# Conv taps read from PSUM, PSUM banks shared in rings, square sums by 32-column products, the FFN in the first rounds, and new engine orders

### What is the reference?

```python
# attention: 16 heads, Dk = Dv = 128
q, k, v = silu(conv4(xn @ q_w)), silu(conv4(xn @ k_w)), silu(conv4(xn @ v_w))   # causal, 4 taps per channel
gk   = -exp(A_log) * softplus(xn @ f_w1 @ f_w2 + dt_bias)
beta = sigmoid(xn @ b_w)
q, k = l2norm(q) * Dk ** -0.5, l2norm(k)
for t in range(512):                       # state S is (128, 128) per head
    S = S * exp(gk[t])[:, None]
    S = S + beta[t] * outer(k[t], v[t] - k[t] @ S)
    o[t] = q[t] @ S
o = rmsnorm(o) * o_norm_w * sigmoid(xn @ g_w1 @ g_w2 + g_b2)
attn = o @ o_w
# FFN, 256 -> 1024 -> 256, fwht = Walsh-Hadamard transform
h = fwht(xn * SU_ug)
h = silu(h @ W_gate.T * s_gate) * (h @ W_up.T * s_up)
ffn = fwht(h * SU_dp) @ W_down.T * s_down
out = x + attn + ffn
```

### What was edited?

VectorE's taps read the projection where TensorE left it in PSUM, and the raw copies go. One-bank tiles come from two rings, three banks for projections, sums and turned values, two for scores; a bank is taken again when the semaphore of its own reader says so. The sums of squares are four products with a 128x32 weight of ones and 320 columns of squares each, transposed on VectorE, in place of ten products with the squares as weights and 64 columns. The first score product joins level 0. The widening of the inverse and its last updates move from GpSimd and VectorE to ScalarE, as does the last step of the gate. The FFN runs in the first rounds with SBUF buffers of its own, loaded near the start, and every engine's order is one loop with offsets by pair.

```diff
+PJ_BANKS, SC_BANKS = (0, 1, 2), (3, 4)
+LEVEL_BANK, SCAN_BANK, OUT_BANK = 5, 6, 7
...
-    pj = ps[:, 0:1024]
-    sc = {l: bank(2 + (l + 1) % 2) for l in range(-1, LEVELS)}
-    sc_last_q = bank(2)
-    x_small, ru_small = bank(4), bank(5)
-    turned_keys = ps[:, 1024:1024 + PAIR * KH * P]
-    tt_p = [ps[:, 2048 + 512 * n:2304 + 512 * n] for n in range(PAIR)]
-    x_p = [ps[:, 2048 + 512 * n:2304 + 512 * n] for n in range(PAIR)]
-    ru_p = [ps[:, 2304 + 512 * n:2560 + 512 * n] for n in range(PAIR)]
-    fin_p = bank(7)[:, 0:D]
-    seq_a, seq_b = ps[:, 3072:3072 + PAIR * P], ps[:, 3328:3328 + PAIR * P]
...
+    level_bank = bank(LEVEL_BANK)
+    x_small, ru_small = level_bank[:, 0:BLK * Q], level_bank[:, BLK * Q:2 * BLK * Q]
+    in_half = level_bank.rearrange("p (c i) -> p c i", i=HALF)
+    seq_a, seq_b = bank(SCAN_BANK)[:, 0:PAIR * P], bank(SCAN_BANK)[:, PAIR * P:2 * PAIR * P]
+    fin_p = bank(OUT_BANK)[:, 0:D]
...
+            sp.dma_start(wa[0][:, :], io["rows_a"][0:P, :]).then_inc(sem["a_rows_loaded0"], 16)
+            sp.dma_start(wb[0][:, :], io["rows_b"][0:P, :]).then_inc(sem["b_rows_loaded0"], 16)
+            sp.dma_start(sb["d"][:, KT * INTER:2 * KT * INTER], io["w_gate"]).then_inc(sem["gate_loaded"], 16)
+            sp.dma_start(sb["d"][:, 0:KT * INTER], io["w_up"]).then_inc(sem["up_loaded"], 16)
+            sp.dma_start(wa[1][:, :], io["rows_a"][P:2 * P, :]).then_inc(sem["a_rows_loaded1"], 16)
+            sp.dma_start(w_down[:, :], io["w_down"]).then_inc(sem["down_loaded"], 16)
+            sp.dma_start(wb[1][:, :], io["rows_b"][P:2 * P, :]).then_inc(sem["b_rows_loaded1"], 16)
...
+            def take_pj(emptied, count):
+                n = len(pj_free)
+                if n >= len(PJ_BANKS):
+                    pe.wait_ge(*pj_free[n - len(PJ_BANKS)])
+                pj_free.append((sem[emptied], count))
+                return bank(PJ_BANKS[n % len(PJ_BANKS)])
...
+            def project_k(g, e, k):
+                if k == 0:
+                    rows_a(g)
+                    pj_at["k", g, e] = take_pj(f"k_taps{e}", HALO * (g + 1))
+                w_at = e * A_HEAD + A_K + P * k
+                last = pe.matmul(pj_at["k", g, e], wa[g % 2][:, w_at:w_at + P], xnT[:, k, :],
+                                 start=(k == 0), stop=(k == KT - 1))
+                if k == KT - 1:
+                    last.then_inc(sem["k_proj"], 1)
...
+            def sums_of_squares(g):
+
+                pe.wait_ge(sem["filled"], 3)
+                pe.wait_ge(sem["q_sq"], g + 1)
+                pe.wait_ge(sem["k_sq"], g + 1)
+                pj_at["ss", g] = take_pj("ss_turned", g + 1)
+                for n in range(NQ):
+                    last = pe.matmul(pj_at["ss", g][quad(n), 0:NORMS * Q], ones[:, :],
+                                     by_chunk(squares[:, :])[:, :, quad(n)], start=True, stop=True)
+                last.then_inc(sem["ss_ready"], 1)
...
-            def sums_of_squares(g):
-
-                take_pj()
-                pe.wait_ge(sem["q_sq"], g + 1)
-                pe.wait_ge(sem["k_sq"], g + 1)
-                for c in range(PAIR + BLK):
-                    last = pe.matmul(pj[:, c * WIDE:(c + 1) * WIDE], squares[:, c * P:(c + 1) * P], sb["ones"][:, :],
-                                     start=True, stop=True)
...
-                    act.activation(by_head(dst)[:, e, :], pj[:, SEQ * e + skip:SEQ * e + cols], ACT.Copy,
-                                   scale=taps[:, e * TAPS + HALO:e * TAPS + TAPS]).then_inc(sem[name + "_tap0"], 1)
-                act.activation(by_head(buf), by_head(pj)[:, :, 0:cols], ACT.Copy).then_inc(sem[name + "_raw"], 1)
-                act.wait_ge(sem[name + "_raw"], g + 1)
-                act.sem_inc(sem["pj_free"], 1)
...
+            def k_tap(g, e):
+                wait(act, sem["keys_turned"], PAIR * (g - 1))
+                wait(act, sem["k_sq"], g - 1)
+                act.wait_ge(sem["k_proj"], PAIR * g + e + 1)
+                act.activation(head_keys(k_s[g % 2], e), pj_at["k", g, e], ACT.Copy,
+                               scale=last_tap(wa[g % 2], A_KT, e)).then_inc(sem["k_tap0"], 1)
...
+            def blocks_out(g):
+
+                act.wait_ge(sem["r_zeroed"], g % 2 + 1)
+                wait(act, sem["u_ready"], NCH * (g - 1))
+                act.wait_ge(sem["r_updated"], SMALL * (g + 1))
+                for n in range(NQ):
+                    last = act.activation(spread(r_t[g % 2][:, :], n, n), in_blocks(r_q)[quad(n)], ACT.Copy)
+                last.then_inc(sem["r_spread"], 1)
...
+            def k_conv(g, n, e):
+
+                if n == 1:
+                    dve.wait_ge(sem["k_tap0"], PAIR * g + e + 1)
+                else:
+                    dve.wait_ge(sem[f"k_taps{e}"], HALO * g + n - 1)
+                to, at = head_keys(k_s[g % 2], e)[:, n:], A_KT + e * TAPS + HALO - n
+                dve.scalar_tensor_tensor(to, pj_at["k", g, e][:, 0:SEQ - n], wa[g % 2][:, at:at + 1], to, ALU.mult,
+                                         ALU.add).then_inc(sem[f"k_taps{e}"], 1)
...
-                        x = by_head(src)[:, e, pad - n + lost:pad - n + cols]
-                        at = e * TAPS + HALO - n
-                        dve.scalar_tensor_tensor(y, x, taps[:, at:at + 1], y, ALU.mult, ALU.add)\
-                           .then_inc(sem[name + "_taps"], 1)
...
+            def turn_sums(g):
+                dve.wait_ge(sem["ss_ready"], g + 1)
+                wait(dve, sem["ssk_step"], 2 * g)
+                dve.transpose(sums[:, :], pj_at["ss", g][:, 0:NORMS * Q]).then_inc(sem["ss_turned"], 1)
...
+            low_rank_b()
+            low_rank_f()
+            low_rank_g()
+            ffn_rotate()
+            ffn_gate_up(0)
+            ffn_gate_up(1)
+            ffn_gate_up(2)
+            ffn_gate_up(3)
+            ffn_gate_up(4)
+            ffn_gate_up(5)
+            for i in range(GROUPS + 4):
+                of_pair(scan_state, i - 3, 1)
+                of_pair(project_k, i - 1, 0, 0)
+                of_pair(x_product, i - 2, 2)
+                of_pair(project_k, i - 1, 0, 1)
+                of_pair(scan_u, i - 3, 1)
+                of_pair(scores, i - 2, 3)
+                of_pair(scan_out, i - 3, 1)
+                of_pair(project_k, i - 1, 1, 0)
+                of_pair(project_k, i - 1, 1, 1)
+                of_pair(r_product, i - 2, 2)
+                if i == 2:
+                    ffn_turn_back(0)
+                of_pair(scan_state, i - 3, 2)
+                of_pair(scores, i - 2, 4)
+                of_pair(project_q, i - 1)
+                of_pair(scan_u, i - 3, 2)
+                of_pair(x_product, i - 2, 3)
+                if i == 2:
+                    ffn_down(0)
+                of_pair(turn_o, i - 4)
+                of_pair(scan_out, i - 3, 2)
+                of_pair(r_product, i - 2, 3)
+                of_pair(scan_state, i - 3, 3)
+                of_pair(scores, i - 2, 5)
+                of_pair(scan_u, i - 3, 3)
+                of_pair(x_product, i - 2, 4)
+                of_pair(turn_v, i - 2, 0)
+                of_pair(project_v, i - 1, 0, 0)
+                of_pair(r_product, i - 2, 4)
+                if i == 2:
+                    ffn_turn_back(1)
+                if i == 1:
+                    ffn_gate_up(7)
+                of_pair(scan_out, i - 3, 3)
+                of_pair(half_scores, i - 2, 0)
+                of_pair(x_product, i - 2, 5)
+                of_pair(half_scores, i - 2, 1)
+                of_pair(r_product, i - 2, 5)
+                of_pair(turn_v, i - 2, 1)
+                of_pair(project_v, i - 1, 0, 1)
+                of_pair(sums_of_squares, i - 1)
+                of_pair(turn_half, i - 2)
+                of_pair(out_product, i - 4)
+                if i == 2:
+                    ffn_down(1)
+                of_pair(x_half, i - 2)
+                of_pair(scores, i - 1, 0)
+                of_pair(r_half, i - 2)
+                of_pair(turn_keys, i - 2, 0)
...
+            norm_weight()
+            ffn_mix_x()
+            ffn_y(0)
+            ffn_y(1)
+            ffn_y(2)
+            ffn_y(3)
+            ffn_mix_tiles(0)
+            ffn_y(4)
+            step_sizes()
+            ffn_mix_tiles(1)
+            ffn_y(5)
+            ffn_mix_tiles(2)
+            for i in range(GROUPS + 3):
+                of_pair(v_conv, i - 1, 1, 1)
+                of_pair(v_conv, i - 1, 2, 1)
+                of_pair(k_conv, i, 1, 0)
+                of_pair(v_conv, i - 1, 3, 1)
+                of_pair(next_state, i - 2, 1)
+                of_pair(k_conv, i, 2, 0)
+                of_pair(update_r, i - 1, 2)
+                of_pair(turn_r, i - 1, 3)
+                of_pair(right_side, i - 2, 2)
+                of_pair(level_masks, i - 1, 3)
+                of_pair(query_factors, i - 2)
+                if i == 0:
+                    ffn_y(6)
+                of_pair(k_conv, i, 3, 0)
```

(147 more changed lines are left out.)

1353 lines of the change are left out of this document (509 added, 844 removed).

### What did one profiled run look like?

The page is one execution under the profiler, slowest core; times in us unless marked ns, Lnnn a source line. Parts: engine busy times, 40 slices in busy tenths (PEclk is TensorE's granted clock), DMA queues, the critical chain, the costliest instruction groups (busy, mean ns, idle before and its releaser), DMA issues.

```text
span 534.5 us, 22537 instructions; the slowest of 8 cores (515.6 to 534.5 us)
## 1 busy us (share of the span) xinstructions
PE 430.4 (81%) x10136; PEld 341.5 (64%) x10136; DVE 268.5 (50%) x614; ACT 190.6 (36%) x358; POOL 268.0 (50%) x241
## 2 busy tenths in 40 slices
PE   1839768888788887897888887897898878986786
PEld 1415458567666686576765686676766777765675
DVE  4041565256533863277432953377525764349454
ACT  2271433425432263425342253424341532032221
POOL 3005645735554747556363746556582556667100
PEclk9777865977568965988577966987597856696799
DMA  8001010000300011000300021000100032000200
GB/s 230 6 20 62 5 54 2 3 2 4 102 2 2 3 42 64 2 2 4 103 3 1 4 64 42 2 2 4 53 2 2 4 119 94 21 6 4 80 2 10
DMA packets 5424, 16.52 MB, mean 31 GB/s; under 512 B 848, under 2 KB 1744, under 8 KB 4944
## 3 DMA queue, kind: packets, MB, share of 16 engines
q1 hardware_dynamic: 4464, 14.48, 8.4%
q10 hardware_dynamic: 864, 0.60, 0.4%
HBM read 14.94 MB, written 0.13 MB: 28 GB/s over the span
## 4 chain that ended last, share of the span: by engine, by line
PE 62%; ACT 13%; issue 13%; DVE 9%; POOL 2%; DMA 1%; ACTq 0%; DVEq 0%; POOLq 0%
PE ps L480 18%; PE ps L652 6%; PE ps L544 5%; PE ps L559 4%; PE ps L621 3%; PE ps L511 3%; PE ps L635 3%; PE ps L660 2%; PE ps L522 2%; PE ps L605 2%; DVE q L1226 2%; ACT k L932 2%; PE ps L687 2%; PE ps L588 2%; ACT level_matrices L934 2%
## 5 line engine op out<-in xcount | busy, mean ns | idle before, releaser
L366 POOL TENSOR_TENSOR kq<-kq,level_matrices 128x640 f32<-128x640 f32 x48 | 69.4, 1446 | 127.5 <-PE ps L511 104.6
L370 POOL TENSOR_TENSOR k<-k,level_matrices 128x512 f32<-128x512 f32 x48 | 62.4, 1300 | 0.0
L1226 DVE SCALAR_TENSOR_TENSOR k<-level_matrices,wa,k 128x511 f32<-128x511 f32 (+2 forms) x48 | 49.4, 1076 | 17.6 <-ACT level_matrices L934 17.6
L544 PE MATMUL ps<-t_q,level_matrices 32*32 32x16 f32 x2048 | 30.9, 197 | 28.3 <-DVE t_q L1307 19.7
L1226 DVE SCALAR_TENSOR_TENSOR v<-level_matrices,wb,v 128x511 f32<-128x511 f32 (+2 forms) x48 | 52.5, 1147 | 0.0
L544 PEld LDWEIGHTS ps<-t_q,level_matrices 32*32 32x32 f32 x2048 | 27.1, 130 | 32.9 <-DVE r_q L1313 15.5
L480 PE MATMUL ps<-xnT,wa 128*128 128x131 f32 (+1 forms) x128 | 42.8, 481 | 6.2 <-ACTq L936 3.5
L652 PE MATMUL ps<-ones,squares 128*128 128x64 f32 x160 | 33.4, 399 | 14.2 <-ACTq L986 7.5
L559 PE MATMUL ps<-r_q,level_matrices 32*32 32x16 f32 x2560 | 36.9, 196 | 9.6 <-ACT level_matrices L1045 5.0
L559 PEld LDWEIGHTS ps<-r_q,level_matrices 32*32 32x32 f32 x2560 | 32.3, 128 | 16.9 <-issue 8.6
L1313 DVE TENSOR_TENSOR r_q<-r_q,ps 128x128 f32<-128x128 f32 x40 | 11.5, 287 | 62.0 <-PE ps L559 60.1
(11 more groups left out here) (161 smaller groups left out, 883.9 us busy)
## 6 DMA issues: line engine op xcount, KB each, us to landing
wa<-in_rows_a SPq DMA_DIRECT2D x8, 652.0 KB, 6.9
wb<-in_rows_b SPq DMA_DIRECT2D x8, 392.0 KB, 4.4
wc<-in_o_w SPq DMA_DIRECT2D x8, 256.0 KB, 4.3
d<-in_w_gate SPq DMA_DIRECT2D x1, 1024.0 KB, 4.6
d<-in_w_up SPq DMA_DIRECT2D x1, 1024.0 KB, 8.0
level_matrices<-in_w_down SPq DMA_DIRECT2D x1, 1024.0 KB, 4.7
small<-in_small_w SPq DMA_DIRECT2D x1, 280.0 KB, 6.0
k_hat<-in_x SPq DMA_DIRECT2D x2, 128.0 KB, 2.9
```

Source lines behind the costliest of these rows:

```text
L366: pool.tensor_tensor(second, second, before[:, :, 0].unsqueeze(2).broadcast_to([P, n, run]), ALU.mult)\
L370: pool.tensor_tensor(first, first, keys_before.unsqueeze(3).broadcast_to([P, PAIR, SEQ >> l, run]), ALU.mult).then_inc(sem["scaled"], 1)
L544: last = pe.matmul(x_small[quad(n), QH * cc:QH * (cc + 1)], in_blocks(at_q[l])[quad(n), cc, :], halves(t[quad(n), cc, :], l, 0), start=Tru ...
L1226: dve.scalar_tensor_tensor(y, x, taps[:, at:at + 1], y, ALU.mult, ALU.add)\
```

### How long did it take before?

| | before |
|---|---|
| measured time | 534.7 us |
| profiled execution, span of its slowest core | 534.5 us |
| other cores' spans | 515.6 to 528.2 us |
| TensorE products busy | 430.4 us (81%) |
| VectorE busy | 268.5 us (50%) |
| GpSimd busy | 268.0 us (50%) |
| ScalarE busy | 190.6 us (36%) |
| mean granted TensorE clock, slowest core | 0.773 |

### What did the forecast say?

TensorE was taken to set the pace, busy 52.7 of 62 us a round. From 534.7 us, 38 us came off the rounds, while about 12 us saved at the end and 12 given back cancelled: 497 us, between 466 and 528 us.

### Did it help?

The edit saved 16.5% of the run time.

The kernel after takes 447.3 us (444.25 to 448.72), the kernel before 535.3 us beside it: a ratio of 0.8345, 95% interval 0.8301 to 0.8389. In some executions the cores of one die run slower than those of the other, whatever the kernel: the times here are medians of all executions, while ratios, mean spans and mean clocks leave those out.

A forecast was written before the change was run, and what follows sets the result against it.

The forecast's parts named there:

- 5.5 us off each of about seven steady rounds: Steady rounds: 3 us less for the sums of squares and 2.5 us of shorter waits, together 38 us.
- The 62 us that it gave a round: Steady round before the change: 62 us, with TensorE busy 52.7 us and waits of 7.7 us a round.
- 0.75 as given for a steady round: TensorE's clock in a steady round, at which its 52.7 us busy of 62 us were read.
- 2.5 us a round: Steady rounds: shorter waits from faster PSUM taps, three banks ending the `pj` waits, and the new order before `x_product`.
- 1.2 was taken: Sums of squares per pair in the new form: 1.2 us, between 0.8 overlapped and 3.4 one after the other.
- The forecast term, 3 us in about seven rounds: Sums of squares on TensorE: from 4.2 us a pair to 1.2 us, 3 us a round less.
- 0.7 us was expected for a tap from PSUM: VectorE's 511-column taps between the inverse's steps: some 700 ns from PSUM in place of 1070 ns from SBUF.
- 12 us were to be given back at the start: Kernel start: the FFN runs ahead of the first projections and waits for 2 MB of weights, costing about 12 us.
- 12 saved at the end: Last 54 us, TensorE busy 39.8 us: the FFN leaves them, saving about 12 us.

### Why was the prediction wrong?

The direction was right and the size was not: 38 us forecast, 88 measured. The forecast took 5.5 us off each of about seven steady rounds; six of them shrank from 58.7 to 45.0 us, 13.7 us each. (The 62 us that it gave a round were one window; the six average 58.7.)

**The main cause is TensorE's granted clock, and the prediction held it fixed.** It took 0.75 as given for a steady round, had no term for a change of it, and counted only microseconds removed. In six steady rounds the clock went from 0.76 to 0.97. The slowest core's span fell by 92 us, in three parts. The sums of squares have 12.3 us less work at the clock of after. The products as a whole, those sums at the two clocks included, take 46.5 us less for the same work: the old sums 18.8 us where they took 33.4, and all other products 365.1 us where they took 397.0. And TensorE is idle for 33.3 us less. So about half of the gain is products that run faster. A second estimate goes by the time spent at 1.2 GHz, whose mean over the cores fell from 227 to 72 us: at the 0.30 to 0.42 us of span per us found across the cores of after and of before, that is 47 to 65 of the 90 us by which the mean span fell.

That the clock itself moves the time is shown by the kernel before with 35.7 us of products that nobody reads put into its waits: mean clock 0.784 to 0.844, time 536.0 to 517.9 us, and 390.2 us for its own products in place of 430.4. Half of the chain had been in view: the waits of up to 1.9 and 1.7 us in two rounds, and the mean clock of 0.75. The other half stood in the trace, outside those rows: the clock at 0.50 behind those waits. The Trainium skill, "TensorE: Matmul & The Clock Gate", section "What's actually happening", says that the default state is the throttled one and activity releases it. The two levels seen here, 0.50 and 1.00, agree; but activity alone did not release it at 254 to 258 us of before, where TensorE was busy all the time and stayed at 0.50.

**The new order was priced by the waits it fills.** The prediction gave the taps, the three banks and the new order together 2.5 us a round, as shorter waits. In the kernel after, putting the 512-column projection products back together, with no work changed, cost 18 us (ratio to before 0.8676 in place of 0.8345, clock 0.88 in place of 0.92). So spread among the 16- and 32-column products they help to keep the clock up. They are not the whole of it: putting them together brought back 36 of the 155 us at 1.2 GHz that went, putting the raw copies back 31, the old sums none (71 us beside 72), and all three at once 76. The other 79 us went with the rest of the change, the bank rings, the other orders, the work moved to ScalarE and the early FFN, and which of these did it stays open. A wait or a light stretch was priced at its own length, and its price includes what the slower products behind it cost: 1.05 for 0.73 us for a group of 64 small products, 3.65 for 1.96 us for the four records of the decay projection.

**The sums of squares: mechanism right, price read at one clock.** 0.8 us a pair was measured where 1.2 was taken, so the column groups do overlap. In the kernel before the new form alone brought 20 us; in the kernel after, putting the old form back cost 10 us, since its products then take 18.8 us and not 33.4. The forecast term, 3 us in about seven rounds, was 21, so it fits the kernel it was read from.

**The taps: the duration right, the consequence missed.** 0.7 us was expected for a tap from PSUM and 0.74 measured. With the raw copies put back the kernel took 464.0 us, 17 us more, with taps of v of up to 2.2 us and 1.23 in the mean, where from PSUM the longest took 0.75. How much of the 17 us is the taps and how much the 22 us of copies on ScalarE stays open. The Trainium skill, "SBUF — State Buffer", section "SBUF: two separate sides", says that VectorE with two SBUF inputs and a GpSimd instruction that reads SBUF take one port pair in turn, each for a whole instruction; the trace agrees: three taps took 4.67 us while GpSimd worked without a break, and two took 1.53 us while it was idle, though no run here took GpSimd's work away. In the prediction all of this was a part of 2.5 us a round.

**The FFN: the cost at the start about right, the saving at the end too large.** 12 us were to be given back at the start and 12 saved at the end. At the start the first key projections begin at 34.9 us in place of 24.0, and the first sums of squares at 47.6 in place of 39.3: 8 to 11 us given back. At the end the part behind the turning of the last pair's 64-row blocks took 31.6 us in place of 35.2 in the mean of the cores, so 4 us were saved and not 12, and on the slowest core it got 3.5 us longer. Its clock was 0.86 to 0.90 on every core with the FFN in it; without, it is 0.93 on two cores and 0.55 on the slowest, and the same products take 16.2 us there and 26.5 us here. That the FFN's products had held the clock is argued; no run put them back.

**The parts are not a sum.** With the old sums, the wide products together and the raw copies all put back at once the ratio to before is 0.9517, 63 us more than after, where the three alone add to 45 (the difference of 18 is 5 to 31 with the intervals combined). The prediction added its terms.

### What carries over to other kernels?

When TensorE sets the pace and its clock row is below 1.0, price the clock first. A line of span against time at 1.2 GHz over the cores gives a first size (here 0.30 to 0.42 us per us), best taken over several executions. Then look up the clock behind each wait and count what the wait does to the products after it. In this kernel wide products between the small ones, in single pieces, beat the same products in blocks by 18 us. A sparse tail has no steady clock: here 0.93 to 0.55 over cores with the same work. To price a move of work to the start, time the first step that it delays, and not a window that also holds a round. A duration read at one clock (33.4 us) is not what the same work costs at the other (18.8 us).

### What did the runs show of the hardware that was not expected?

- Work that nobody needs made a kernel faster: 112 more records, 35.7 us busy, 18 us less time, with the kernel's own products 40 us less busy.
- TensorE can be busy for whole windows at 1.2 GHz: at 254 to 256 us of before it was busy 2.00 of 2.00 us with a clock of 0.50, and so it was from 264 to 268 us.
- With all eight cores at work, after is granted 1.00 in most of its steady rounds (0.95 to 0.97 over 270 us on each of the eight cores), so eight busy cores did not hold this float32 kernel below 2.4 GHz.
- A slower clock costs small products less than wide ones: 0.73 to 1.05 us for 64 products of 16 columns, 1.96 to 3.65 us for the four 512-column records of the decay projection, both in the kernel before.
- The same work in one execution took 28.2 us on one core and 37.9 on another, at clocks of 0.93 and 0.55.
